# A two-layer graph network: VectorE's constants in PSUM, one bank for the segment sums, one instruction for the dot product

**Profile.** One profiled execution on the slowest core, in us unless ns is written; L12 is line 12 of the kernel. 1 busy time (PEld: TensorE's weight loads), 2 busy tenths in 40 slices (PEclk: granted clock), 3 DMA queues, 4 the chain that ended last, 5 costly groups with the idle time before them and its releaser, 6 DMA issues.

```text
span 2387.9 us, 34045 instructions
## 1 busy us (share of the span) xinstructions
PE 1709.8 (72%) x10691; PEld 1424.4 (60%) x10691; DVE 1266.8 (53%) x2063; ACT 538.9 (23%) x666; POOL 1750.2 (73%) x1706
## 2 busy tenths in 40 slices
PE   4788887878888788878766666666666667576664
PEld 3666666767676667666655555555555656555553
DVE  6665665555655565555533334455455445445544
ACT  3223311211221222122141212222221222222122
POOL 4777777777777777777647777777777777777773
PEclk7899998898888898889868778778787787878877
DMA  7232222222222222222222222222222222222221
GB/s 187 80 87 80 83 71 75 69 65 75 72 64 74 72 63 73 75 61 72 58 66 60 58 56 60 55 63 63 56 62 59 58 61 59 60 57 63 62 57 38
DMA packets 157682, 162.98 MB, mean 68 GB/s; under 512 B 62602, under 2 KB 128068, under 8 KB 157500
## 3 DMA queue, kind: packets, MB, share of 16 engines
q0 software_dynamic: 53632, 109.29, 17.5%
q1 hardware_dynamic: 75303, 38.99, 6.0%
q10 hardware_dynamic: 28693, 14.02, 2.1%
HBM read 143.29 MB, written 18.80 MB: 68 GB/s over the span
## 4 chain that ended last, share of the span: by engine, by line
POOL 63%; issue 30%; DMA 4%; PE 2%; DVE 1%; POOLq 1%; ACT 1%; ACTq 0%; SPq 0%; DVEq 0%
POOL gx L710 33%; POOL gx L640 30%; DMA gx<-x_table,ids 1%; DMA ids<-in_ids 1%; DMA base_i_d<-x1T 1%; POOLq L89 0%; DMA x_table<-mid 0%; DMA dst_table<-mid 0%; PE ps L1156 0%; PE ps L1012 0%; PE ps L1133 0%; PE ps L1302 0%; PE ps L1261 0%; DMA w_up<-in_w_up 0%; DMA gx<-src_table,ids 0%
## 5 line engine op out<-in xcount | busy, mean ns | idle before, releaser
L640 POOL DMA_INDIRECT gx<-x_table,ids x832 | 866.8, 1042 | 293.1 <-issue 263.6
L710 POOL DMA_INDIRECT gx<-src_table,ids x832 | 849.2, 1021 | 274.9 <-issue 266.0
L1133 PE MATMUL ps<-onehot,mid 128*128 128x128 f32 x3328 | 398.6, 279 | 6.9 <-DVE mid L1503 6.1
L1133 PEld LDWEIGHTS ps<-onehot,mid 128*128 128x128 f32 x3328 | 391.8, 196 | 13.2 <-DVE mid L1503 6.3
L1221 PE MATMUL ps<-rel_in,ones_bf 1*128 1x512 bf16 x208 | 81.7, 482 | 395.9 <-DMA rel_in<-rel_d 330.6
L1684 DVE TENSOR_TENSOR mid<-ps,gx 128x1024 f32<-128x1024 f32 x104 | 127.4, 1225 | 444.4 <-DMA gx<-src_table,ids 443.0
L1234 PEld LDWEIGHTS ps<-bwin,onehot_t 128*128 128x128 f32 x1664 | 315.0, 291 | 62.5 <-issue 62.3
L1234 PE MATMUL ps<-bwin,onehot_t 128*128 128x128 f32 x1664 | 341.9, 389 | 0.0
L1487 DVE TENSOR_TENSOR prod<-gx,rhat 128x768 f32<-128x768 f32 x104 | 100.1, 963 | 423.5 <-DMA gx<-x_table,ids 423.5
L1056 PEld LDWEIGHTS ps<-w,hid 128*128 128x128 f32 x1664 | 274.3, 251 | 26.8 <-ACT hid L838 22.4
L1056 PE MATMUL ps<-w,hid 128*128 128x128 f32 x1664 | 278.5, 338 | 10.5 <-ACT hid L838 10.3
(11 more groups left out here) (205 smaller groups left out, 1581.4 us busy)
## 6 DMA issues: line engine op xcount, KB each, us to landing
gx<-x_table,ids POOLq DMA_INDIRECT x832
gx<-src_table,ids POOLq DMA_INDIRECT x832, 2.5
emb_in<-emb_d SPq DMA_DIRECT2D x208, 48.0 KB
bwin<-dst_table SPq DMA_DIRECT2D x104, 62.5 KB
emb_d<-onehot_t SPq DMA_DIRECT2D x39, 128.0 KB, 2.7
mid<-in_x_t SPq DMA_DIRECT2D x13, 256.0 KB, 5.8
x_table<-mid ACTq DMA_DIRECT2D x13, 256.0 KB, 5.6
ids<-in_ids SPq DMA_DIRECT2D x208, 8.0 KB
```

The source lines that it names most:

```text
L640: pool.indirect_dma_start(out=gx[s][:, t, :], out_offset=None, in_=x_table, in_offset=bass.IndirectOffsetOnAxis(ap=ids[s][:, t:t + 1], axi ...
L710: pool.indirect_dma_start(out=gx[s][:, t, :], out_offset=None, in_=src_table, in_offset=bass.IndirectOffsetOnAxis(ap=ids[s][:, t:t + 1], a ...
L1133: mm = pe.matmul(ps[:, 6 + s, c * W:c * W + W], mid[s][:, t, c * F:c * F + F], onehot[s][:, t, :], start=(t == 0), stop=(t == TPG - 1))
```

**Old kernel.**

| what | value |
|---|---|
| median of 3 runs | 2388.15 us (2384.42 to 2392.02) |
| profiled execution: span | 2387.9 us |
| PE (matmul) busy | 1709.8 us, 72% |
| DVE busy | 1266.8 us, 53% |
| ACT busy | 538.9 us, 23% |
| POOL busy | 1750.2 us, 73% |
| moved by DMA | 162.98 MB, mean 68 GB/s |

**Task.**

```python
    # layer 1, per edge
    ss = xs[senders]
    vv = xv[senders]
    m0 = w[:, 0] * ss
    m1 = w[:, 1][:, :, None] * ss[:, :, None] * Y1[:, None, :]
    m2 = w[:, 2][:, :, None] * vv
    m3 = w[:, 3] * (jnp.einsum('emc,ec->em', vv, Y1) / SQ3)
    mid_s = jnp.concatenate([m0, m3], axis=1)
    mid_v = jnp.concatenate([m1, m2], axis=1)
    msg_s = jax.ops.segment_sum(mid_s, receivers, num_segments=num_nodes)
    msg_v = jax.ops.segment_sum(mid_v, receivers, num_segments=num_nodes)
    ...
    # layer 2, per edge
    msg_in = jnp.concatenate([x[src], x[dst], edge_attr], axis=-1)
    msgs = jnp.maximum(msg_in @ mW1 + mb1, 0.0) @ mW2 + mb2
    agg = jax.ops.segment_sum(msgs, dst, num_segments=num_nodes)
    cnt = jax.ops.segment_sum(jnp.ones((dst.shape[0],), x.dtype), dst, num_segments=num_nodes)
```

**Change tried.** The column numbers are copied into PSUM, to bank 7 in layer 1 (once, at the start) and bank 5 in layer 2. In layer 1 each group's unit vectors are copied there too, behind the column numbers. `build_onehot` reads the column numbers, and the two products with unit vectors read those vectors, from PSUM. Segment sums use bank 6 alone in layer 1 and bank 4 alone in layer 2, so a sum waits until the window of the group before it has been added. The two additions of the dot product become one `tensor_reduce`.

```diff
+CONST1, CONST2 = 7, 5
...
-                        if live(n - 4, NG):
-                            pe.wait_ge(acc_add, n - 3)
+                        if live(n - 3, NG):
+                            pe.wait_ge(acc_add, n - 2)
...
-                                mm = pe.matmul(ps[:, 6 + s, c * W:c * W + W],
+                                mm = pe.matmul(ps[:, 6, c * W:c * W + W],
...
-                        if live(n - 4, NG):
-                            pe.wait_ge(acc2_add, n - 3)
+                        if live(n - 3, NG):
+                            pe.wait_ge(acc2_add, n - 2)
...
-                                    ps[:, 4 + s, c * W:c * W + W],
+                                    ps[:, 4, c * W:c * W + W],
...
+            dve.tensor_copy(ps[:, CONST1, 0:W], iota_i[:]).then_inc(iota_placed, 1)
...
-            def build_onehot(n, s):
-                return dve.tensor_tensor(onehot[s][:], along(iota_n[:], 1, TPG),
+            def build_onehot(n, s, bank):
+                return dve.tensor_tensor(onehot[s][:], along(ps[:, bank, 0:W], 1, TPG),
                                          along(rel[:, bass.ds(n * TPG, TPG)], 2, W), ALU.is_equal)
...
+                unit_ps = ps[:, CONST1, W:W + 3 * TPG].rearrange("p (t c) -> p t c", c=3)
+                dve.tensor_copy(unit_ps, rhat[:, bass.ds(n * TPG, TPG), :]).then_inc(vstep, 1)
...
-                unit = along(rhat[:, bass.ds(n * TPG, TPG), :], 3, MUL)
+                unit = along(unit_ps, 3, MUL)
                 dve.wait_ge(gathered[s], 128 * r + 128)
+                dve.wait_ge(vstep, n * VS + 1)
                 dve.tensor_tensor(prod[:], xv, unit, ALU.mult).then_inc(vstep, 1)
...
-                dve.wait_ge(vstep, n * VS + 1)
-                dve.tensor_tensor(dot[:], prod[:, :, 0, :], prod[:, :, 1, :], ALU.add).then_inc(
-                    vstep, 1)
                 dve.wait_ge(vstep, n * VS + 2)
+                dve.tensor_reduce(dot[:], prod[:].rearrange("p t c k -> p t k c"), AX,
+                                  ALU.add).then_inc(vstep, 1)
+                dve.wait_ge(vstep, n * VS + 3)
                 dve.tensor_tensor(vec[:, :, :, 0, :], along(m[:, :, MUL:2 * MUL], 2, 3), unit,
                                   ALU.mult).then_inc(vstep, 1)
-                dve.wait_ge(vstep, n * VS + 3)
-                dve.tensor_tensor(dot[:], dot[:], prod[:, :, 2, :], ALU.add).then_inc(vstep, 1)
...
             def layer2(general):
+                dve.wait_ge(tab_ready, NC if general else NC - EARLY)
+                dve.tensor_copy(ps[:, CONST2, 0:W], iota_n[:]).then_inc(iota_placed, 1)
+                dve.wait_ge(iota_placed, 2)
```

More of the change, by code:

```diff
@@ L355, in gnn_kernel @@
         range_step = sem("range_step")
+        iota_placed = sem("iota_placed")
         side2_cnt, side2_means, side2_zstep, side2_stored = (
@@ L1478, in messages @@
                 if not general:
-                    build_onehot(n, s)
+                    build_onehot(n, s, CONST1)
                 m = mid[s][:]
@@ L1544, in step @@
                         dve.wait_ge(seg_done, n)
-                        add_window(n - 1, 6 + (1 - s), acc_add)
+                        add_window(n - 1, 6, acc_add)
                     if isinstance(n, int) and n == 0:
@@ L1555, in layer1 @@
                     run_passes(dve, 1, HEAD, step)
+            dve.wait_ge(iota_placed, 1)
             dve.wait_ge(acc_cleared, 2)
@@ L1677, in step @@
                             dve.wait_ge(seg2_done, n - 2)
-                        build_onehot(n - 1, o).then_inc(onehot_built, 1)
+                        build_onehot(n - 1, o, CONST2).then_inc(onehot_built, 1)
                         dve.wait_ge(gathered2[o], 128 * (r + s))
@@ L1694, in step @@
                         dve.wait_ge(seg2_done, n - 1)
-                        add_window(n - 2, 4 + s, acc2_add)
+                        add_window(n - 2, 4, acc2_add)
                     if beside:
```

**Outcome.** Run time went down by 5.1%.

The changed kernel takes 2267.6 us (2266.43 to 2270.68, 4 runs) against 2389.2 us before (median of 4 runs, 2384.42 to 2392.02). The ratio is 0.949, with a 95% interval of 0.948 to 0.951: faster by 5.1%. The profiled execution spans 2264.8 us, 123.1 us less than the one before.

A forecast was written before the change was run, and what follows sets the result against it. The prediction took GpSimd's indirect gathers to bound both layers: 2388 us less 116 us (136 us of excess, about 20 us kept) made 2272 us, raised to 2276 us for a lagging TensorE, with a range of 2255 to 2312 us.

The forecast's parts named there:

- What bounds the kernel: Both layers: GpSimd's 1,664 indirect gathers set the pace, VectorE, TensorE and ScalarE only follow; one gather's length counts.
- What stretches the gathers: Both group loops: a VectorE instruction with two SBUF inputs holds back a gather starting under it; a PSUM input does not.
- the single bank: Segment sums: one PSUM bank costs nothing, as the window is added before TensorE comes to the next sum.
- the two additions: Layer 1's dot product: listed among the two-SBUF instructions that the change removes; no size of their own given.
- an excess of 136 us: Gathers of both layers, time over the 0.95 us floor: 77 us in layer 1 and 59 us in layer 2.
- 20 us of it: Node work between the groups and the embedding at the head keep two SBUF inputs and about 20 us of excess.
- The 4 us: Layer 1: TensorE, busy for over 80%, may lag and hold some gathers, moving the forecast from 2272 to 2276 us.
- messages would come late: Rival: single bank chains TensorE to VectorE, gathers wait for buffers, 0.5 us in each of 208 steps, 2415 us; slower 0.04.

**Why the prediction was right, and by how much it missed.**

**The main cause.** The kernel runs at the pace of GpSimd's 1,664 indirect gathers. A gather that started under a VectorE instruction with two SBUF inputs was held until 0.82 us after that instruction's end, instead of taking 0.95 us. The change gives those instructions a PSUM input in place of an SBUF one. The gathers' busy time fell from 1716.0 to 1592.9 us, by 123.1 us, and the profiled span fell by 123.1 us; the medians fell by 121.6 us, to 2267.6 us.

**What bounds the kernel: right.** The prediction said that only the length of a gather counts. The idle time ahead of the gathers stayed (568.0 and 568.8 us), while VectorE's busy time rose by 36.7 us and the kernel still became faster. TensorE's mean granted clock rose as well, from 0.837 to 0.852 in the two profiled executions, but it does not make the difference: the kernel with the unit vectors alone in SBUF was granted 0.852 too and spans 30.6 us more, and no gather came earlier for a faster TensorE, as the unchanged idle time shows.

**What stretches the gathers: right, and shown by undoing it.** With the column numbers alone read from SBUF again the kernel took 2365.96 us, 98.4 us more, at an unchanged length of the one-hot. With the unit vectors alone read from SBUF again it took 2297.44 us, 29.8 us more, all in layer 1, the only layer that uses them. So about three quarters of the gain comes from the one-hot and one quarter from the two products. The two sum to 128.2 us, a little over the whole of 121.6 us. The four runs with the column numbers in SBUF spread over 16 us, and a hold under one instruction also changes where the next gathers fall; which of the two makes the difference is not shown.

The Trainium skill, "SBUF — State Buffer", section "Who interferes with whom", says that a VectorE instruction with two SBUF inputs contends with a GpSimd instruction that reads SBUF, that one with at most one SBUF input outside the two-port modes does not, and that the issue order decides who waits. The traces agree on which form holds a gather: 158 gathers were long under the one-hot of two SBUF inputs and none under that of one. They agree on the order as far as the gather goes: one that started 0.09 us ahead of the first vector product was not held. The same section of the Trainium skill tells of a probe in which `tensor_tensor` did not stall DMA; here it did hold indirect gathers, which read their row numbers from SBUF, and the measurement decides.

**The dot product and the single bank.** The prediction counted the two additions among what held gathers, and the single bank as free. With two additions put back the kernel took 2268.66 us, so this part is worth nothing measurable: ten gathers were long under the first addition of 0.42 us, by 1.1 us together. The kernel before with the single bank alone took 2389.09 us against 2389.5 us, so the bank is free there; in the changed kernel TensorE waited 5.4 us in all for the additions ahead of its sums of layer 1, which held no gather.

**The size: two small terms too large.** The prediction took an excess of 136 us over a shortest gather of 0.95 us and let 20 us of it stay for the work between the groups. After the change only 832 x 0.010 + 832 x 0.004 = 12 us are left above 0.95 us, so that term was 8 us too large. The 4 us that it added for a TensorE that begins to lag did not appear in the gathers' idle time. With 12 us left and without the 4 us the sum would have been 2388 - 124 = 2264 us; the measured 2267.6 us lies between it and the forecast 2276 us.

**How near the next limit is.** The prediction feared that messages would come late, and so free the buffers of the gathers late, through a lagging TensorE or the single bank. A group's gathers in layer 1 wait for the messages of two groups earlier. In the timelines these were ready 5.1 us (median) ahead of the first of the gathers before the change and 4.2 us after it, and never less than 2.1 us ahead. So the margin shrank by about 1 us, and no gather of layer 1 was held for its buffer. What GpSimd waited for, in the trace after (us in total, times, longest):

```profile
POOL gx L642 <- issue: 252.2, 780, 3.2
...
POOL gx L642 <- DVE mid L1507: 14.0, 46, 0.3
```

The second row, which the trace before does not have, looks like such a wait and is none. Its 46 gathers are the sixth or seventh of their group of eight, while the program waits for messages only ahead of the first, and their idle time is the usual 0.30 us. The releaser is inferred from which event came last: the messages of the group just before happened to end in that gap or just ahead of it.

**What to carry to other kernels.**

Where GpSimd's indirect DMAs set the pace, read the spread of their durations, not only their sum, and look which VectorE instruction runs when a long one starts. If it has two SBUF inputs, put the constant or the smallest of them into PSUM: in this kernel the instructions took the same time and stopped holding the gathers. Count the price per instruction from the meetings in the trace, since length and phase decide it: 208 one-hots of 1.22 us were worth 98 us, 208 additions of 0.42 us nothing that could be measured.

**What the runs showed of the hardware.**

- Each of the 266 held gathers of the kernel before in the table ended 0.80 to 0.85 us after the VectorE instruction, whatever its own start.
- The edge is a few hundredths of a microsecond wide. In the kernel with the unit vectors in SBUF, none of the 36 gathers that started 0.01 to 0.10 us ahead of the first vector product was held. Of the 19 that started 0.00 to 0.03 us after it, 7 were. The 28 that started later and early enough for a hold to show were all held; one that started 0.05 us after it took 1.72 us.
- Where a gather slipped in just as the VectorE instruction began, VectorE lost little. In the kernel before (start us, duration us, engine):

```profile
842.63 1.30 DVE L1443 TENSOR_TENSOR onehot<-iota_n,rel 128x1024 f32<-128x1024 f32 x1 [0.23 <-issue]
842.67 0.95 POOL L640 DMA_INDIRECT gx<-x_table,ids  x1 [0.30 <-issue]
```

  The gather that started 0.04 us after the one-hot was not held, and the one-hot took 1.30 us instead of 1.22 us. That is the longest of the 208: none was stretched by anything like the 0.95 us of a gather.
- Some VectorE instructions with one SBUF input held gathers too. The cast of float32 to bfloat16 at the head of layer 1 held all 9 gathers that started under it in the changed kernel, and a `tensor_scalar` that writes bfloat16 held 9 of 9. Two cases of the timeline after (start us, duration us, engine):

```profile
106.93 0.42 DVE L1398 CAST onehot_t<-hrelu 128x512 bf16<-128x512 f32 x1
107.11 1.06 POOL L642 DMA_INDIRECT gx<-x_table,ids  x1 [0.30 <-issue]
...
1405.73 0.40 DVE L1629 TENSOR_SCALAR emb_in<-acc 3x512 bf16 x1
1405.86 1.10 POOL L712 DMA_INDIRECT gx<-src_table,ids  x1 [0.30 <-issue]
```

  Both end 0.82 or 0.83 us after the instruction. The same section of the Trainium skill says that `cast` and `tensor_scalar` can enter two-port modes that hold GpSimd off; these rows fit that, though no run here varied the mode.
- The reduction held none: in the changed kernel 20 gathers started under it early enough for a hold to show, and none was long. A reciprocal of 3.35 us held none of 21. In the timeline of the kernel with the column numbers in SBUF:

```profile
1815.24 3.35 DVE L1632 RECIPROCAL hid<-hid 128x512 f32<-128x512 f32 x1
1815.28 0.95 POOL L712 DMA_INDIRECT gx<-src_table,ids  x1 [0.30 <-issue]
1816.53 0.94 POOL L712 DMA_INDIRECT gx<-src_table,ids  x1 [0.30 <-issue]
1817.78 0.95 POOL L712 DMA_INDIRECT gx<-src_table,ids  x1 [0.30 <-issue]
```
